# Weight loads on ScalarE's queue, weight preparation a step earlier, att ahead of key in two steps, and the last two sums tile by tile

## The chip, the cores and the metric

The kernel runs on one core of a Trainium2 chip. The metric is the device time of one execution in microseconds (us). The engines are TensorE (PE), VectorE (DVE), ScalarE (ACT), GpSimd (POOL) and SyncE (SP). Each takes its own instructions in order, and they meet at semaphores. Besides them there are DMA queues, which SP and POOL start transfers on, and after the change ACT too.

## The reference

One layer over an image batch `x` of 4 x 128 channels x 128 x 128 pixels; a token is the 128 channels of one pixel.

```python
x = x + conv_ref(_ln_c(x), ...)            # both orientations of the image, which give the same tokens
#   t = ln(t; g0, b0)
#   t = t + silu(ln(t; g1, b1)) @ W_out.T                      "att"
#   y2 = ln(t; g2, b2);  wht = y2 @ W_whiten.T
#   k = relu(wht @ W_key.T) ** 2;  kv = k @ W_value.T          "key", "value"
#   r = sigmoid(wht @ W_recep.T);  t = t + r * kv              "recep"
t = tokens(x)
t = t + ffn(ln(t), router_w, router_b, expert_w, expert_b)     # 8 experts, softmax gates of the best 2
return from_tokens(t)
```

Everything is fp32 (some products are split into a high and a low part).

## The kernel before

The tokens are cut into 128 groups of 512 (four tiles of 128). A software pipeline takes one group through seven stages. In step s, group s is normalised for the first time (t0), group s-1 goes through z1, silu and att to t1, group s-2 through z2 and the keys, group s-3 through value to x1, group s-4 through z3, the router and the eight experts, and groups s-5 to s-7 are summed over the experts and stored. Steps 0 to 8 and the last ones are written out one by one, and those between run in a loop of four steps; the change touches written-out steps alone. Each engine has a function `step` that issues its part in a fixed order, and a dictionary handed to `run_steps` says ahead of which step a preparation is run.

What the prediction's steps follow:

- **Loads.** SP issues everything: the identity, x of group 0 (four DMAs a group, L328), the rows g0, b0 and wout, x of group 1, four columns, whiten, key and recep (together "mix"), the expert and router weights, wvalue, and then x of group 2, which waits until group 0's x has been transposed. ACT waits for mix ahead of its first step.
- **First group.** DVE's `prepare_first` transposes x (L712), doubles the rows (L655 to L657, after the rows have landed), takes statistics, and POOL raises the variance to the power -1/2 (L938). DVE then makes `centred` (L717) and t0 (L740), takes t0's statistics, and POOL's L920 gives rstd for up to three rows of statistics at once, L923 the shift. ACT normalises z1 and z2 (L555) with them, PE transposes these (L413), and ACT takes silu (L591).
- **Weight preparation.** `prepare_mix` stands ahead of step 2 on PE and DVE. PE multiplies whiten by key and recep (L398, L399), DVE copies and scales (L666 to L670), PE takes column means (L402, L403), and DVE makes `full`, mix_hi and mix_lo (L672 to L678). Inside it PE also makes the experts' means (L389 to L392), and DVE adds them (L682, L683). PE's `prepare_mix` ends with waits for mix_lo and for these sums. DVE's `prepare_experts`, ahead of step 3, splits the expert weights (L689, L691).
- **A step on PE** (L424 to L544): transpose z3; value tile 0; transpose z2; value tiles 1 to 3; router (L461); transpose z1; four key products (L379 to L381); att (L499), which waits for silu; recep (L507); the experts.
- **A step on ACT**: z3_hi and z3_full; z2_hi; normalise z1; z2_full, which waits for DVE's z2_lo (L753); silu; relu and square of the four key blocks; gate_tanh (L614), which waits for recep; normalise z3; the experts' tile 1 weighted (L636); normalise z2.
- **The end.** The eight expert results of a group are added by POOL's DMAs, transposed by DVE (L842) and stored by SP (L365, four DMAs). For groups 126 and 127 PE adds and transposes at once, 36 transposes into one bank (`turn_sum`, L420), ACT copies the bank to `y_out` (L620), and SP stores it in four DMAs (L361). Group 126 has its sum in step 132, after the experts of group 127; group 127 in step 134, into the same bank `turn_b` and the same half of `y_out`. SP stores 126, then 125 (through POOL and DVE), then 127.

## Time and profile before

| | |
|---|---|
| median of 3 runs | 2065.64 us (2061.57 to 2066.1) |
| the profiled execution: its time | 2064.78 us |
| its span, first to last instruction | 2062.9 us |
| PE, DVE, ACT, POOL busy, share of the span | 98%, 92%, 89%, 55% |
| mean granted TensorE clock | 0.993 of full speed |

A time in the text is a moment counted from the span's start, unless it is called a duration. A row of the timeline gives its start, its duration, the engine, the line, the operation, and what it wrote and read; in brackets stands the idle time of the engine before it and what ended it.

### The profile page before, as it was taken

To read this page: it belongs to the slowest core of one execution; us is meant where nothing else is said; L and a number is where in the kernel's file an instruction comes from. 1 tells how busy PE (TensorE), PEld (TensorE's weight loads), DVE (VectorE), ACT (ScalarE), POOL (GpSimd) and SP (SyncE) were. 2 spreads that over 40 slices of the span, in tenths; PEclk is the share of its full clock that TensorE was granted. 3 is DMA by queue.
4 is the path that set the end of the run, shared out by engine and by line. 5 is a ranking of instruction groups with operands and counts; after the bars stand their busy time and mean duration, and the time that the engine had idled before them with its cause. 6 is when DMAs were issued, how large, how long until landed. Compare 5 with 4: busy or idle time off the path is not lost.

```text
span 2062.9 us, 49194 instructions
## 1 busy us (share of the span) xinstructions
PE 2016.7 (98%) x13404; PEld 1759.6 (85%) x13404; DVE 1905.3 (92%) x6162; ACT 1838.8 (89%) x4484; POOL 1128.3 (55%) x1554
## 2 busy tenths in 40 slices
PE   4999999999999999999999999999999999999998
PEld 2888888888888888888888888888888888888887
DVE  5799999999999999999999999999999999999975
ACT  2899999999999999999999999999999999999984
POOL 1355555555555555555555555555555555555552
PEclk8999999999999999999999999999999999999999
DMA  2399999999999999999999999999999999999987
GB/s 67 64 176 187 185 188 187 180 190 188 181 190 186 180 189 189 181 190 185 183 186 191 182 186 189 183 184 190 184 184 189 186 182 189 184 183 190 184 158 147
DMA packets 241032, 366.88 MB, mean 178 GB/s; under 512 B 27363, under 2 KB 159715, under 8 KB 224868
## 3 DMA queue, kind: packets, MB, share of 16 engines
q0 software_dynamic: 91008, 297.84, 75.6%
q1 hardware_dynamic: 149988, 68.63, 14.6%
q8 instruction: 15, 0.25, 0.0%
q14 instruction: 21, 0.17, 0.0%
HBM read 35.01 MB, written 33.55 MB: 33 GB/s over the span
## 4 chain that ended last, share of the span: by engine, by line
PE 96%; ACT 1%; DVE 1%; issue 1%; POOL 1%; DMA 0%; SPq 0%; DVEq 0%; ACTq 0%; POOLq 0%
PE psum L442 22%; PE psum L379 17%; PE psum L381 17%; PE psum L380 17%; PE psum L413 9%; PE psum L499 6%; PE psum L507 5%; PE psum L461 2%; ACT z L555 0%; POOL rstd L920 0%; DMA wout<-in_w_out_t 0%; ACT weighted L636 0%; DVE bn L696 0%; PE psum L420 0%; DVE centred L717 0%
## 5 line engine op out<-in xcount | busy, mean ns | idle before, releaser
L832 DVE TENSOR_TENSOR weighted<-psum,gates 128x1024 f32<-128x1024 f32 x384 | 465.5, 1213 | 46.4 <-PE psum L381 31.5
L442 PE MATMUL psum<-wvalue,squared 128*128 128x128 f32 x4096 | 502.6, 276 | 0.0
L442 PEld LDWEIGHTS psum<-wvalue,squared 128*128 128x128 f32 x4096 | 481.0, 193 | 0.1
L555 ACT ACTIVATE z<-t,shift,rstd 128x128 f32<-128x128 f32 x1024 | 425.0, 512 | 13.8 <-POOL shift L923 10.6
L379 PE MATMUL psum<-exp_hi,z_hi 128*128 128x512 f32 x1024 | 415.9, 406 | 1.3 <-DVE weighted L832 1.0
L879 POOL DMA_DIRECT2D weighted<-weighted x378 | 406.1, 1074 | 4.9 <-issue 4.8
L381 PE MATMUL psum<-exp_hi,z_lo 128*128 128x512 f32 x1024 | 404.5, 395 | 0.0
L380 PE MATMUL psum<-exp_lo,z_hi 128*128 128x512 f32 x1024 | 404.4, 395 | 0.0
L920 POOL TENSOR_TENSOR rstd<-var_eps,minus_half 128x12 f32<-128x12 f32 (+1 forms) x129 | 290.1, 2248 | 163.4 <-DVE var_eps L706 163.4
L598 ACT ACTIVATE relu<-psum 128x512 f32<-128x512 f32 x512 | 304.1, 594 | 16.6 <-PE psum L381 3.0
L603 ACT ACTIVATE squared<-relu 128x512 f32<-128x512 f32 x512 | 307.9, 631 | 0.0
L636 ACT ACTIVATE weighted<-psum,gates 128x128 f32<-128x128 f32 x1024 | 278.1, 382 | 30.8 <-PE psum L381 30.8
L413 PE MATMUL psum<-ident,z 128*128 128x128 f32 x1536 | 239.6, 279 | 36.6 <-ACT z L555 29.9
L900 POOL TENSOR_TENSOR paced<-minus_half 128x1 f32<-128x1 f32 x132 | 43.8, 333 | 389.7 <-DMA weighted<-weighted 384.5
L413 PEld LDWEIGHTS psum<-ident,z 128*128 128x128 f32 x1536 | 178.8, 142 | 79.9 <-issue 52.0
L381 PEld LDWEIGHTS psum<-exp_hi,z_lo 128*128 128x128 f32 x1024 | 193.4, 189 | 45.4
L379 PEld LDWEIGHTS psum<-exp_hi,z_hi 128*128 128x128 f32 x1024 | 193.8, 189 | 41.5 <-DVE weighted L832 1.4
L380 PEld LDWEIGHTS psum<-exp_lo,z_hi 128*128 128x128 f32 x1024 | 193.7, 189 | 39.5
L555 ACT ACTIVATE z<-x,shift,rstd 128x128 f32<-128x128 f32 x512 | 210.9, 497 | 2.2 <-POOL shift L912 2.2
L379 PE MATMUL psum<-z_hi,mix_hi 128*128 128x512 f32 x512 | 212.8, 416 | 0.0
L910 POOL TENSOR_TENSOR rstd<-var_eps,minus_half 128x4 f32<-128x4 f32 x128 | 133.8, 1045 | 140.6 <-DVE var_eps L706 140.4
L381 PE MATMUL psum<-z_hi,mix_lo 128*128 128x512 f32 x512 | 202.6, 396 | 0.0
(95 smaller groups left out, 3707.5 us busy)
## 6 DMA issues: line engine op xcount, KB each, us to landing
weighted<-weighted POOLq DMA_DIRECT2D x126, 1024.0 KB, 8.8
weighted<-weighted POOLq DMA_DIRECT2D x126, 512.0 KB, 6.1
x_in<-in_x SPq DMA_DIRECT2D x512, 64.0 KB, 3.2
t<-x_tok POOLq DMA_DIRECT2D x128, 256.0 KB, 5.9
out<-y_out SPq DMA_DIRECT2D x512, 64.0 KB, 1.6
weighted<-weighted POOLq DMA_DIRECT2D x126, 256.0 KB, 6.6
weighted<-x POOLq DMA_DIRECT2D x126, 256.0 KB, 3.8
raw_exp<-in_expert_w SPq DMA_DIRECT2D x1, 512.0 KB
```

Source lines behind the costliest of these rows:

```text
L379: pe.matmul(dst, lhs_hi, rhs_hi, start=True, stop=False)
L380: pe.matmul(dst, lhs_hi, rhs_lo, start=False, stop=False)
L381: return pe.matmul(dst, lhs_lo, rhs_hi, start=False, stop=True)
L413: last = pe.transpose(dst[:, i * P:(i + 1) * P], src_tile(i), ident[:])
L442: last = pe.matmul(value[:, t * C:(t + 1) * C], squared[:, j, t * P:(t + 1) * P], wvalue[:, j, :], start=(j == 0), stop=(j == HB - 1))
L555: last = act.activation(dst[:, t, :], src[:, t, :], ACT.Identity, bias=shift[:, row, t:t + 1], scale=rstd[:, row, t:t + 1])
L598: act.activation(relu[:, j, :], hidden[j][:], ACT.Relu).then_inc(relu_ready, 1)
L603: act.activation(squared[:, j - 1, :], relu[:, j - 1, :], ACT.Square).then_inc(squared_ready, 1)
L636: last = act.activation(weighted[:, q, e, t * C:(t + 1) * C], expert_pairs[t % PAIRS][:, e * C:(e + 1) * C], ACT.Copy, scale=gates[:, t, e ...
L832: dve.tensor_tensor(weighted[:, q, :, t * C:(t + 1) * C], expert_pairs[t % PAIRS].rearrange("p (e c) -> p e c", e=E), gates[:, t, :].unsqu ...
L879: pool.dma_start(weighted[:, slot, 0:n].rearrange("p e t -> p (e t)"), weighted[:, slot, n:2 * n].rearrange("p e t -> p (e t)"), accum_op= ...
L920: pool.tensor_tensor(rstd[:, lo:hi], var_eps[:, lo:hi], minus_half[:, 0:hi - lo], ALU.pow).then_inc(rstd_t_ready, 1)
```

## The change

- SP loads x of group 0, then the identity, x of group 1 and x of group 2. The fifteen weight loads go to ACT's queue, ahead of its first step: rows, whiten, key, recep, columns, experts, wvalue. Behind them ACT runs a Silu on one column, then waits for mix as before.
- DVE's `prepare_first`: the statistics of x come ahead of the doubling of the rows, and x of group 1 is transposed after `centred` of group 0.
- `prepare_mix` moves ahead of step 1 on PE and DVE, without the experts; `prepare_experts` ahead of step 2 on both, with the experts' means, their sums and the split on DVE; PE waits there for mix_lo and the sums.
- In steps 2 and 3 PE runs att ahead of the keys. In step 2 ACT normalises z1 ahead of z2_hi.
- `turn_sum` goes tile by tile (0, 2, 1, 3), each after its own weighted tile. It runs in step 131 for group 126, ahead of the router of group 127 and into `turn_a`, and in step 132 for group 127, into `turn_b`. ACT's copies and SP's stores keep their steps; each store is one DMA, with a semaphore of its own.

```diff
+ATT_FIRST = (2, 3)
+SUM_ORDER = (0, 2, 1, 3)
...
         @block.sync
-            load(ident[:], identity, ident_loaded)
             load_x(0, 0)
-            load(g0_row[:], ln0_g.unsqueeze(0).to_broadcast([P, C]), rows_loaded)
...
+            sp.dma_start(ident[:], identity).then_inc(ident_loaded, 16)
             load_x(1, 1)
...
                     if direct(g):
                         sp.wait_ge(last_y_ready, lasts(place))
-                        for i in range(QUADS):
-                            rows = slice(i * BLOCK, (i + 1) * BLOCK)
-                            sp.dma_start(out_groups[rows, g // PER_IMAGE, g % PER_IMAGE, :], y_out[rows, 1 - k, :]).then_inc(y_stored[1 - k], 16)
+                        sp.dma_start(out_groups[:, g // PER_IMAGE, g % PER_IMAGE, :], y_out[:, 1 - k, :]).then_inc(last_y_stored, 16)
...
         @block.tensor
             def prepare_experts():
                 pe.wait_ge(experts_loaded, 16 * EXPERT_LOADS)
-                pe.wait_ge(t1_ready, 1)
+                pe.wait_ge(silu_ready, 1)
...
-                prepare_experts()
                 pe.wait_ge(scaled_ready, 1)
...
+            def turn_sum(dst, g, done):
+                slot = g % UNROLL
+                for n, i in enumerate(SUM_ORDER):
+                    wait_weighted(pe, g, i)
+                    tok = slice(i * P, (i + 1) * P)
+                    for e in range(E + 1):
                         last = pe.matmul(dst[:, tok], weighted[:, slot, e, tok] if e < E else x1[:, slot, i, :], ident[:],
...
+                if isinstance(s, int) and s - 5 in (GROUPS - 2, GROUPS - 1):
+                    turn_sum((turn_a, turn_b)[s - 3 - GROUPS], s - 5, last_y_turned)
...
+                if isinstance(s, int) and s in ATT_FIRST:
+                    multiply_att()
+                    multiply_key()
+                else:
+                    multiply_key()
+                    multiply_att()
...
-                    turn_sum(turn_b, g % UNROLL, last_y_turned)
...
-            run_steps(pe, step, {2: prepare_mix, 4: await_experts})
+            run_steps(pe, step, {1: prepare_mix, 2: prepare_experts, 4: await_experts})
...
         @block.scalar
+                if isinstance(s, int) and s == 2:
+                    normalise_z1()
+                    split_z2()
+                else:
+                    split_z2()
+                    normalise_z1()
...
-                    act.wait_ge(y_stored[1 - k], load_count(place - 2, 1 - k))
+                    if lasts(place) == 1:
+                        act.wait_ge(y_stored[1 - k], load_count(place - 2, 1 - k))
+                    else:
+                        act.wait_ge(last_y_stored, 16)
...
+            load(g0_row[:], ln0_g.unsqueeze(0).to_broadcast([P, C]), rows_loaded)
+            load(b0_row[:], ln0_b.unsqueeze(0).to_broadcast([P, C]), rows_loaded)
+            load(wout[:], w_out_t, rows_loaded)
+            load(whiten[:], w_whiten, mix_loaded)
...
+            load(wvalue[:], w_value_t.rearrange("(j p) c -> p j c", p=P), experts_loaded)
+            act.wait_ge(constants_ready, 1)
+            act.activation(warmed[:], minus_half[:, 0, 0:1], ACT.Silu)
             act.wait_ge(mix_loaded, 16 * MIX_LOADS)
...
         @block.vector
+            def prepare_experts():
                 dve.wait_ge(expert_means_done, 1)
...
                 turn_x(0, 0, 0)
-                prepare_rows()
                 dve.wait_ge(x_tok_ready, 1)
                 pair_statistics(x_tok[:, 0], X).then_inc(bn_ready, 1)
+                dve.wait_ge(constants_ready, 1)
                 dve.wait_ge(bn_ready, 1)
                 moments_to_rows(slice(X, X + 1), var_eps_ready)
+                prepare_rows()
+                make_centred(0, 0)
                 turn_x(1, 1, 1)
-                make_centred(0, 0)
...
-            run_steps(dve, step, {0: prepare_first, 2: prepare_mix, 3: prepare_experts})
+            run_steps(dve, step, {0: prepare_first, 1: prepare_mix, 2: prepare_experts})
```

## Rows read from the trace of the kernel before

**Rows 1.** Busy time by stretch, one step; instructions in brackets, then clock, DMA share, GB/s.

```profile
84.92:100.47 15.55, 15.55 (x107) 13.60 (x105) 14.26 (x47) 14.31 (x36) 6.90 (x10) 1.00 0.52 106
```

**Rows 2.** Timeline, 0 to 20 us: start, duration, engine, line, operation [idle before].

```profile
1.22 1.85 SPq L328 DMA_DIRECT2D x_in<-in_x  x4
4.67 0.71 DVE L712 STREAM_TRANSPOSE x_tok<-x_in 128x512 f32<-128x512 f32 x1 [4.67 <-DMA x_in<-in_x]
...
8.40 0.23 DVE L655 TENSOR_SCALAR g_row<-g_row 128x128 f32<-128x128 f32 x1 [3.01 <-DMA wout<-in_w_out_t]
...
10.11 1.03 POOL L938 TENSOR_TENSOR rstd<-var_eps,minus_half 128x4 f32<-128x4 f32 x1 [8.50 <-DVE var_eps L706]
...
11.17 1.14 DVE L717 SCALAR_TENSOR_TENSOR centred<-x_tok,neg_mean,g_row 128x128 f32<-128x128 f32 x4 [0.60 <-POOL rstd L938]
...
15.17 1.64 POOL L920 TENSOR_TENSOR rstd<-var_eps,minus_half 128x8 f32<-128x8 f32 x1 [4.03 <-DVE var_eps L706]
...
17.17 1.28 ACT L555 ACT_TABLE_LOAD   x1 [17.17 <-POOL shift L923]
17.32 0.71 DVE L712 STREAM_TRANSPOSE x_tok<-x_in 128x512 f32<-128x512 f32 x1 [2.23 <-DMA x_in<-in_x]
```

**Rows 3.** Busy time by stretch: PE, PEld, DVE, ACT, POOL, clock, DMA share, GB/s.

```profile
10.00:17.00 7.00, 0.00 (x0) 0.00 (x0) 4.43 (x15) 0.00 (x0) 2.78 (x3) 1.00 0.90 228
...
44.00:46.00 2.00, 2.00 (x7) 1.55 (x7) 0.00 (x0) 1.82 (x4) 0.00 (x0) 0.55 0.00 0
...
66.00:68.00 2.00, 1.50 (x9) 1.21 (x8) 1.83 (x7) 1.59 (x5) 0.30 (x2) 0.57 0.33 90
```

**Rows 4.** Timeline, 22 to 49 us: steps 1 and 2.

```profile
22.26 2.07 PE L499 MATMUL psum<-wout,silu 128*128 128x128 f32 x8 [0.91 <-ACT silu L591]
...
26.22 2.27 POOL L920 TENSOR_TENSOR rstd<-var_eps,minus_half 128x12 f32<-128x12 f32 x1 [9.13 <-DVE var_eps L706]
...
29.70 0.68 DVE L666 COPY merged<-psum 128x512 f32<-128x512 f32 x1
...
33.00 0.75 DVE L672 SCALAR_TENSOR_TENSOR full<-merged,cols,psum 128x512 f32<-128x512 f32 x1 [1.77 <-PE psum L403]
...
35.12 1.28 DVE L682 TENSOR_TENSOR full_exp<-psum,raw_exp 128x512 f32<-128x512 f32 x2
...
36.57 1.08 PE L413 MATMUL psum<-ident,z 128*128 128x128 f32 x4 [3.61 <-issue]
...
45.87 1.05 PE L499 MATMUL psum<-wout,silu 128*128 128x128 f32 x8
...
48.82 2.29 POOL L920 TENSOR_TENSOR rstd<-var_eps,minus_half 128x12 f32<-128x12 f32 x1 [17.09 <-DVE var_eps L706]
```

**Rows 5.** Timeline, 52 to 69 us: steps 3 and 4.

```profile
52.97 1.22 DVE L691 TENSOR_TENSOR exp_lo<-full_exp,exp_hi 128x1024 fp32r<-128x1024 f32 x1
53.13 1.11 PE L413 MATMUL psum<-ident,z 128*128 128x128 f32 x4 [4.22 <-ACT z L555]
...
63.24 0.60 ACT L614 ACTIVATE gate_tanh<-psum 128x512 f32<-128x512 f32 x1
...
68.11 1.12 PE L413 MATMUL psum<-ident,z 128*128 128x128 f32 x4 [0.61 <-ACT z L555]
```

**Rows 6.** Timeline of PE, DVE, ACT and SP, the last 22 us.

```profile
2041.52 0.43 PE L461 MATMUL psum<-z_full,full_rout 128*32 128x128 f32 x8 [1.57 <-ACT z_full L568]
...
2049.55 3.65 PE L420 MATMUL psum<-ident,weighted 128*128 128x128 f32 x32
...
2054.29 0.71 DVE L842 STREAM_TRANSPOSE y_out<-weighted 128x512 f32<-128x512 f32 x1 [3.32 <-DMA weighted<-x]
...
2056.08 2.34 SPq L365 DMA_DIRECT2D out<-y_out  x4
...
2058.84 0.60 ACT L620 ACTIVATE y_out<-psum 128x512 f32<-128x512 f32 x1 [4.56 <-DMA out<-y_out]
2059.46 1.73 SPq L361 DMA_DIRECT2D out<-y_out  x4
```

More of the change, by code:

```diff
@@ L188, in metaformer_layer @@
         paced = sb("paced", [P, 3, UNROLL])
+        warmed = sb("warmed", [P, 1])
         y_out = sb("y_out", [P, SLOTS, TOKENS])
@@ L414, in turn @@
                 last.then_inc(done, 1)
-            def turn_sum(dst, slot, done):
-                for e in range(E + 1):
-                    for i in range(TILES):
-                        tok = slice(i * P, (i + 1) * P)
+            def turn_sum(dst, g, done):
[4 more added lines that the diff above has]
+                    for e in range(E + 1):
                         last = pe.matmul(dst[:, tok], weighted[:, slot, e, tok] if e < E else x1[:, slot, i, :], ident[:],
-                                         is_transpose=True, start=(e == 0 and i == 0), stop=(e == E), skip_group_check=True)
+                                         is_transpose=True, start=(e == 0 and n == 0), stop=(e == E), skip_group_check=True)
                 last.then_inc(done, 1)
@@ L488, in step, with multiply_key @@
-                g = s - 1
-                if live(g):
-                    wait_for(pe, silu_ready, g)
-                    if isinstance(g, int) and g == 0:
-                        pe.wait_ge(rows_doubled, 1)
-                    if live(s - 5):
-                        wait_weighted(pe, s - 5, 2)
-                    else:
-                        wait_for(pe, t1_ready, s - 2)
-                    for t in range(TILES):
-                        last = pe.matmul(att[:, t * C:(t + 1) * C], silu[:, t * P:(t + 1) * P], wout[:], start=True, stop=True)
-                    last.then_inc(att_done, 1)
+                def multiply_key():
+                    wait_for(pe, z2_lo_ready, s - 2)
+                    for j in range(HB):
+                        g = s - 2
+                        if live(g):
+                            if j == 1:
+                                wait_first(pe, (logits_ready, s - 4, 1, 0), (relu_ready, s - 3, HB, 0))
+                            elif live(s - 5):
+                                wait_weighted(pe, s - 5, 3 if j == 0 else 1)
+                            else:
+                                wait_for(pe, relu_ready, s - 3, HB)
+                            if j == 2:
+                                wait_for(pe, gated_kv_ready, s - 3)
+                            cut = slice(j * P, (j + 1) * P)
+                            split_product(hidden[j][:], mix_hi[:, cut], mix_lo[:, cut], z2_hi[:], z2_lo[:]).then_inc(key_done, 1)
@@ new lines, in multiply_att @@
+                def multiply_att():
+                    g = s - 1
+                    if live(g):
+                        wait_for(pe, silu_ready, g)
+                        if isinstance(g, int) and g == 0:
+                            pe.wait_ge(rows_doubled, 1)
+                        if live(s - 5):
+                            wait_weighted(pe, s - 5, 2)
+                        else:
+                            wait_for(pe, t1_ready, s - 2)
+                        for t in range(TILES):
+                            last = pe.matmul(att[:, t * C:(t + 1) * C], silu[:, t * P:(t + 1) * P], wout[:], start=True, stop=True)
+                        last.then_inc(att_done, 1)
@@ L508, in step @@
                     last.then_inc(recep_done, 1)
-                place = s - 7
-                g = y_group(place)
-                if live(place) and direct(g):
-                    wait_weighted(pe, g, SCALAR_TILE)
-                    wait_weighted(pe, g, TILES - 1)
-                    pe.wait_ge(z3_lo_ready, count(GROUPS - 1))
-                    if lasts(place) > 1:
-                        pe.wait_ge(last_y_ready, lasts(place) - 1)
-                    turn_sum(turn_b, g % UNROLL, last_y_turned)
                 g = s - 4
```

84 lines of the change are left out of this document (35 added, 49 removed).

## The prediction

> **What bounds the kernel now.** I read the page first: PE is busy for 98% of the span. Then the chain of waits, which says whether that share is the limit: from about 68 us to the last experts it runs through PE almost alone. Then the busy times by stretch: in a full step PE is busy for all of its 15.55 us, and ACT and DVE for about 14.3 [rows 1]. The looped steps are untouched, so nothing is to be had there. What is left is the head, in which PE waits for others, and the tail after the last expert product. These I read row by row from the timeline, because each has its own limit at each moment.
>
> In the head the reader is to see four waits. DVE sits 3.01 us for the rows of the first norm while x is already there [rows 2]. DVE's mix preparation, 29.70 to 35.12, and the sums behind it hold PE's transpose of z2 until 36.57, and PE's idle time before it is 3.61 [rows 4]. In step 2 att comes behind all the keys, starts at about 45.9, and the next power on POOL, 48.82, follows from it; POOL had been idle for 17.09 us [rows 4]. The same again in step 3, up to the z2 transpose of step 4 at 68.11 [rows 5]. In the tail the two sums stand behind the last expert product, one after the other, and the second copy waits 4.56 us for the first store to land [rows 6].
>
> **The head, step by step.** I follow one moment at a time, give its time after the change and, in brackets, its shift.
>
> First power. x of group 0 is issued ahead of the identity, 0.47 us sooner (the four issues take 1.85, so one takes 0.46) [rows 2]. The weights now land beside it, so I count 0.4: x is there at 4.3. From x to the power took 10.11 - 4.67 = 5.44, of which 3.01 was the wait for the rows and about 0.5 their doubling; the other 1.9 stays: power at 6.2. Rows: ACT issues three loads from 0.75, the last at 1.7; the last one took 4.3 us to land when SP issued it, so they are there at 6.0 and doubled at about 6.7. The power's result comes 1.06 later (10.11 to 11.17), at 7.25, so the doubling costs nothing as long as the rows land by 6.7; each microsecond after that is lost in full. From `centred` to the next power took 15.17 - 11.17 = 4.0; x of group 1 is now transposed inside it, 0.7. Second power: 11.95 (-3.2).
>
> z1 of group 0. Power 1.64 and shift take 1.9, so ACT normalises at 13.9 and ends at 15.6; the table load of 1.28 that stood here is gone [rows 2]. But PE now stands in the mix preparation, and that waits for DVE, which makes `centred` of group 1 first, from 13.65 to 14.8. From the first copy to the end of PE's means took 33.00 - 29.70 = 3.3, to the end of mix_lo 35.12 - 29.70 = 5.4 [rows 4]. So PE transposes z1 at 18.1, and DVE is free at 20.2. The warm-up of ACT's table is thus worth nothing here: its cover is the 2.5 us between 15.6 and 18.1. Without that cover it would be worth 1.3.
>
> Power of step 1. From the z1 transpose to att's start took 2.0, from att's start to the power 26.22 - 22.26 = 3.96 [rows 4]. DVE must first make t0 and statistics of group 1 (1.9 us, from 20.2 to 22.1), which just fits. Power: 24.1 (-2.1). Of the 3.2, 1.1 went to the mix work that is now inside this chain.
>
> z2 transpose of step 2. Power and shift take 2.55, z2 on ACT 1.65, ready at 28.35. PE also waits for the experts' sums: DVE makes `centred` of group 2 until 27.6 and the sums (1.28 and a short one) until 28.95. PE at 29.0 (-7.6): the mix preparation no longer stands in front. ACT normalises z1 of group 1 until 30.0, PE transposes it by 31.2. Then a new wait: the split of the expert weights (1.9, of which exp_lo is 1.22 [rows 5]) and t0 of group 2 (1.1) are ahead of z2_lo on DVE, so z2_lo ends at 32.7, and z2_full is ahead of silu on ACT. Silu ends at 34.1.
>
> Power of step 2. att at 34.1 instead of about 45.9, in front of the keys. PE has been idle for some 3 us, so I take the slow time of eight such products, 2.07, not 1.05 [rows 4]. To the power again 3.96: 38.1 (-10.7).
>
> z2 transpose of step 3. It does not get all of this. ACT normalises z2 only behind gate_tanh, and that is behind keys and recep. Keys from 36.1; twelve products took 5.1 us at the low clock and 2.8 at the full one (chain of waits: 0.43 and 0.23 each). The clock was granted at 0.50 when the work of step 2 began before and rose late in the stretch 44 to 46, whose mean is 0.55 [rows 3], some 5 us into dense work. So I take the keys as ending at 40.3, recep at 41.2, the last square at 41.9, gate_tanh at 42.5, z2 at 44.15. PE: 44.2 (-8.9). If all of it is at the full clock, the power decides: 38.1 + 2.55 + 1.65 = 42.4 (-10.7). All slow: 45.5 (-7.6).
>
> z2 transpose of step 4. Before, 15.0 us after the last one [rows 5]. Now att precedes the keys and must wait for silu, about 0.8 of PE idle, and takes 0.9, so keys, recep, squares and gate_tanh (before: 63.24 to 63.84) end 1.7 later. z3 and z2 follow on ACT, 3.2: 67.1 + 1.7 = 68.8 in the old times, 0.7 worse than 68.1, since the power no longer decides. Against that, PE's transposes and values ran at the low clock for 3 us in step 3, which costs 1.3 and is likely gone, as PE is idle there for only about 2 us instead of 4.2. I take -8.7, between -6.9 (no clock gain, keys slow) and -11.5. From here the old order of work and the old cold stretch in step 4 (clock 0.57 in 66 to 68 [rows 3]) follow in both kernels, and PE is the bound, so the shift stays. **Head: -8.7.**
>
> **The tail**, in the old times. The sum of group 126 takes 3.9 (36 transposes, 32 of them 3.65 [rows 6]) and now starts at 2039.8 in PE's idle time; its four tiles are ready by about 2040.8. It runs until 2043.7, so the router starts 2.2 later than 2041.5. It keeps PE at work, and the experts of group 127, which ran partly at half clock before (7.4 us), should take 5.6: they end at 2049.7, as before. If they stay slow, 1.8 later. The sum of 127 goes tile by tile behind DVE and ends near 2053.7, and its copy at 2054.3 instead of 2059.4. The wait for the first store is no limit any more: that copy is made at about 2049.8. Next in line is another chain: group 125, summed by POOL's DMAs, is transposed at 2054.29 in any case, until 2055.0. SP then issues its four stores (1.9 to 2.3) and behind them the one of 127, at about 2057.2; before, the last issue started at 2060.8 and the span ended 2.1 later. One DMA of four times the size may take longer: with 2.1 to 3.4, 2059.3 to 2060.6 against 2062.9. **Tail: -3.1**, between -2.1 and -4.2; the copies' 5 us are not to be had, because POOL's chain takes their place.
>
> Sum: -11.8, from 2064.78 for the profiled execution to 2053.0. That execution lies 0.86 under the median of the three; I forecast 2053.4. With the bounds of both parts: -9.0 to -15.7, 2049.1 to 2056.6.
>
> **The rivals.** (a) The loads get in each other's way. Between 10 and 17 us the DMA engines were at a share of 0.90 [rows 3], and x of group 2, issued from 12.2, was used at 17.32 [rows 2]. It is issued from about 5 now, with the expert weights beside it, and DVE transposes it ahead of `centred` of group 1 and the mix preparation. It must be there by about 12.1. About 1.9 to 2.2 MB are to come by then; at 228 GB/s from 2 us on that is 10.4 to 11.6, so it just holds. If it comes at 17.3 as before, mix starts at 19.9 instead of 14.8: 5.1 lost, 2058.5. The Trainium skill ("DMA: Bandwidth & Descriptors", section "Issuing engines are not separate DMA queues") says that DMAs of all issuing engines run on the same 16 DMA engines and interleave, so that a second issuing engine saves the issue time alone. By that rule this rival gains weight; how much of the share is interleaving no row of this trace shows. Chance 0.13.
>
> (b) The change only pays in the tail: ACT's fifteen issues take longer than SP's. At 0.46 to 0.59 each (1.85 and 2.34 for four [rows 2, 6]) ACT is free at 9 to 11, with the table load. It has to be by 16.4, where an issue takes 0.95. At 1.6 each it is free at 26, 9.7 are lost of the head, and only the tail's 3 stay: about 2063, no change that can be measured. No issue row is near that. Chance 0.07.
>
> (c) Slower: the same mechanism from 2.0 us an issue on, where 16 us are lost: 2069. A longer wait for mix or the rows acts likewise. Chance 0.04.
>
> **How the numbers follow.** The forecast has 0.76, (a) 0.13, (b) 0.07, (c) 0.04. About 0.2%, 4.1 us, is what a measurement can tell here, as the three runs themselves span 4.5. Faster: forecast and (a), 0.89. Same 0.07, slower 0.04. The range takes the forecast's own bounds, a little on the low side for the clock's chance, and (a): 2048.5 to 2059.
>
> **What would show it.** In the profile after: the power of L938 at 6 to 7 and no wait for the rows in front of `centred`; the mix copies at about 15; z2's transposes in steps 2, 3 and 4 near 29, 44 and 59; att of step 2 near 34 and of step 3 ahead of the keys; then full steps of 15.5. At the end a POOL-bound tail: the last issue of SP behind the stores of group 125, and ACT's last copy 3 us before it. The prediction is wrong if DVE waits for x of group 2 or for the rows, if ACT normalises z1 of group 0 later than 16, or if a full step changes from 15.5.

## The result and the profile after

The change takes 2060.78 us (median of 20 runs, 2058.47 to 2063.25) against 2065.87 for the kernel before in the same series (20 runs, 2061.57 to 2067.92): ratio 0.9978, 95% interval 0.9971 to 0.9985, that is -5.1 us. Forecast was -12 and a range of 2048.5 to 2059: the direction was right, the size was not, and the time lies outside the range. The profiled execution of the change took 2062.01 (span 2060.2; before 2064.78 and 2062.9).

The stretch that repeats is unchanged. The row that answers to [rows 1] is one full step (columns as there):

```profile
83.62:99.17 15.55, 15.55 (x107) 13.62 (x105) 14.27 (x47) 14.33 (x36) 6.90 (x10) 1.00 0.52 105
```

PE is busy in all of its 15.55 us, so what the change did lies in the head and in the tail. One untouched step between them differs in the two profiles all the same. In step 126, written out behind the loop, PE waits 2.6 us for ACT in both (until 1971.97 before, until 1970.57 after), and after the change the granted clock, third figure from the end, then falls to 0.50:

```profile
1972.00:1974.00 2.00, 2.00 (x6) 1.62 (x5) 0.00 (x0) 1.47 (x4) 0.93 (x2) 0.50 0.94 166
```

Before, the clock stayed at 1.00 there. From router to router it took 18.19 us before and 19.76 after. PE has this wait in all 17 profiles of this document and the clock falls behind it in 11, so the 1.6 us are not shown to be the change's doing; they make it look worse in this pair of profiles. The timeline of the head, all engines but PE, answers to [rows 2] (start, duration, engine, line, operation, idle before):

```profile
0.74 0.42 ACTq L544 DMA_DIRECT2D g_row<-in_ln_g  x1
0.75 1.81 SPq L330 DMA_DIRECT2D x_in<-in_x  x4
...
8.00 0.71 DVE L732 STREAM_TRANSPOSE x_tok<-x_in 128x512 f32<-128x512 f32 x1 [8.00 <-DMA x_in<-in_x]
...
10.01 1.15 POOL L959 TENSOR_TENSOR rstd<-var_eps,minus_half 128x4 f32<-128x4 f32 x1 [8.41 <-DVE var_eps L726]
...
11.28 1.14 DVE L737 SCALAR_TENSOR_TENSOR centred<-x_tok,neg_mean,g_row 128x128 f32<-128x128 f32 x4 [1.01 <-POOL rstd L959]
...
16.02 1.64 POOL L941 TENSOR_TENSOR rstd<-var_eps,minus_half 128x8 f32<-128x8 f32 x1 [4.87 <-DVE var_eps L726]
...
18.04 1.65 ACT L549 ACTIVATE z<-t,shift,rstd 128x128 f32<-128x128 f32 x4 [7.65 <-POOL shift L944]
```

x of group 0 is issued earlier than before, at 0.75, and is used later: at 8.00, where the kernel before had it at 4.67 [rows 2]. The rows of the first norm are there in time (DVE no longer waits for them), so the first power is where it was, 10.01 against 10.11, and the second is 0.85 later, 16.02 against 15.17. The wait of 3 us moved from the rows to x. The chain of waits begins with it (start, length, what ended last):

```profile
2.13 5.84 DMA x_in<-in_x
```

PE's timeline over the next stretch answers to [rows 4]:

```profile
12.34 2.05 PE L375 MATMUL psum<-keyrecep,whiten 128*128 128x512 f32 x2 [12.34 <-DMA cols<-in_ln_b]
...
20.45 2.08 PE L378 MATMUL psum<-scaled,over_c 128*128 128x512 f32 x2 [5.64 <-DVE scaled L690]
...
22.75 1.06 PE L400 MATMUL psum<-ident,z 128*128 128x128 f32 x4
24.68 2.08 PE L493 MATMUL psum<-wout,silu 128*128 128x128 f32 x8 [0.87 <-ACT silu L594]
26.55 1.92 PE L387 MATMUL psum<-raw_exp,less_over_c 128*128 128x512 f32 x2
28.39 2.07 PE L388 MATMUL psum<-exp_bias,over_c 1*128 1x512 f32 x2
...
37.02 1.94 PE L400 MATMUL psum<-ident,z 128*128 128x128 f32 x8 [1.50 <-issue]
41.91 2.07 PE L493 MATMUL psum<-wout,silu 128*128 128x128 f32 x8 [2.95 <-ACT silu L594]
```

The experts' means run from 26.55 to 35.5, 9.0 us (two halves, of which one is shown, and the router's). One product of 128x512, two instructions in the trace, takes 1.9 to 2.1 here; in the kernel before and in runs shown below it takes 1.0 to 1.1. I read this as TensorE at 1.2 GHz against 2.4. The reading is from durations: the column of the granted clock says 1.00 until 63.9 us in this profile, although the distance from one key product to the next falls from 0.43 to 0.23 at about 46.8. Where the column does say 0.50, in rows_distinct from 28 to 40 us, the eight instructions of z2's turn and of att take the same 2.08 as att here. So z2 of step 2 is turned at 37.02, not at the 29.0 of the forecast (36.57 before [rows 4]). Att of step 2 does come ahead of the keys, at 41.91 against 45.87, but z2 of the next two steps is turned at 52.28 and 67.86, against 53.13 and 68.11 [rows 5]. The z3 turn of step 5, with which the steady pace begins, stands at 83.46 against 84.76: in these two profiles the head has brought 1.3 us.

The tail, timeline of PE, DVE, ACT and SP, answers to [rows 6]:

```profile
2039.54 0.60 PE L400 MATMUL psum<-ident,z 128*128 128x128 f32 x4
2039.98 1.04 PE L409 MATMUL psum<-ident,weighted 128*128 128x128 f32 x8
...
2049.55 0.65 ACT L626 ACTIVATE y_out<-psum 128x512 f32<-128x512 f32 x1
...
2054.22 0.60 ACT L626 ACTIVATE y_out<-psum 128x512 f32<-128x512 f32 x1 [4.03 <-PE psum L409]
2055.00 0.71 DVE L863 STREAM_TRANSPOSE y_out<-weighted 128x512 f32<-128x512 f32 x1 [3.48 <-DMA weighted<-x]
2055.74 1.77 SPq L352 DMA_DIRECT2D out<-y_out  x4
2057.55 0.44 SPq L348 DMA_DIRECT2D out<-y_out  x1
```

The last copy is made at 2054.22 (forecast 2054.3), the chain through POOL's DMA ends at 2055.71, and SP issues the last store at 2057.55 (forecast 2057.2). From the last z3 turn to the end of the span it is 20.64 us; before, 23.55 (2039.35 to 2062.9): -2.9, forecast -3.1. The experts of group 127 took 5.7 (2044.36 to 2050.1) where they had taken 7.2, as forecast, with the sum of group 126 in PE's idle time ahead of them. Head and tail make -4.2, the spans differ by -2.7, and the steps between took 1956.1 instead of 1954.6, which step 126 accounts for.

### The profile page after: what moved, and what is told of

It is laid out like the page before. It is cut to its first block, busy times and chain, and to the rows that moved or that the text cites. A ratio compares the mean times of both kernels' runs of the same rounds, so it can differ in the third digit from the quotient of the medians.

```text
span 2060.2 us, 49185 instructions
## 1 busy us (share of the span) xinstructions
PE 2020.4 (98%) x13404; PEld 1761.2 (85%) x13404; DVE 1905.9 (93%) x6162; ACT 1837.6 (89%) x4484; POOL 1126.3 (55%) x1554
## 4 chain that ended last, share of the span: by engine, by line
PE 96%; issue 1%; DVE 1%; DMA 1%; ACT 1%; POOL 0%; SPq 0%; POOLq 0%; DVEq 0%; ACTq 0%
PE psum L431 22%; PE psum L367 17%; PE psum L369 17%; PE psum L368 17%; PE psum L400 9%; PE psum L493 6%; PE psum L508 6%; PE psum L453 2%; DMA weighted<-weighted 0%; DMA x_in<-in_x 0%; ACT z L549 0%; PE psum L388 0%; PE psum L387 0%; DVE centred L737 0%; DMA weighted<-x 0%
## 5 line engine op out<-in xcount | busy, mean ns | idle before, releaser
L549 ACT ACTIVATE z<-t,shift,rstd 128x128 f32<-128x128 f32 x1024 | 425.0, 512 | 17.6 <-POOL shift L944 14.4
```

The lines of the kernel that those rows point to most:

```text
L549: last = act.activation(dst[:, t, :], src[:, t, :], ACT.Identity, bias=shift[:, row, t:t + 1], scale=rstd[:, row, t:t + 1])
```

## The experiments

Each run is compared with the kernel before on the same chip in the same series. A result gives the median in us, its ratio to the kernel before with the 95% interval, and the difference of the medians. The medians of the kernel before were 2065.01 (tail_only to att_never), 2065.04 (rows_on_chip to array_kept_busy), 2065.73 (busy_to_step_4, busy_key_first, weights_late, one_queue) and 2064.56 (busy_key_first_2, busy_weights_late, change_kept_busy). At the end of this section a table holds three moments of every profile. One caution goes with it: tail_only has the head of the kernel before, and its profile still reaches step 5 2.8 us sooner, as its key products of step 2 come to full clock some 2.6 us earlier; and its span is then only 1.7 under that of the kernel before, tail included. A moment of one profile tells causes of 3 us and more, or a shift that begins at a place of its own and holds.

**The tail alone** (kernel before, with the end of the change: sums tile by tile from the last z3 turn on, one store for each).

```
-  turn_sum(turn_b, g % UNROLL, last_y_turned)     # behind the last experts
+  turn_sum((turn_a, turn_b)[s - 3 - GROUPS], s - 5, last_y_turned)   # behind the value
```

> The kernel before with the end of the change alone: the two last sums tile by tile, in steps 131 and 132, stored in one DMA each. Theory A (the prediction's tail was right, and the head gives little): span from the transpose of z3 of group 127 to the end 20.6 us instead of 23.55, so -2.9 of the time, about two thirds of the change's gain; POOL's chain for group 125 ends last. Theory B (the whole measured gain of 5.1 sits in the tail, the head gives nothing): -5. Theory C (the sum ahead of the router is paid back): less than 1.

2063.13 (11 runs), 0.9989 [0.9980, 0.9998]: -1.9. The tail is worth 2 to 3 us, as its profile (-2.9) and this median say (the interval is 0.4 to 4.1); the head of the change has to answer for the rest.

**ACT's loads held back until x is there.**

```
+  act.wait_ge(x_loaded[0], 64)
   load(g0_row[:], ln0_g.unsqueeze(0).to_broadcast([P, C]), rows_loaded)
```

> The change, with ACT waiting until x of group 0 has landed before it issues its first load. Theory A (the loads on ACT's queue keep x of group 0 back, 8.00 instead of 4.67): x is transposed at 4.2 to 4.7; the rows land at about 8.5 and the first norm's centred starts near 9.2 instead of 11.3, the second power near 14 instead of 16.0, and all moments up to step 2 come 2 earlier: time 2 to 3 under the change's. Theory B (x is late for another reason, such as its place ahead of the identity or the start of the queues): x stays at 8. Theory C (the loads' volume decides anyway): x is early, but the mix weights land after 15 and the second power is no earlier than 16.

2061.62 (10 runs), 0.9979 [0.9970, 0.9988], no different from the change, and so theory C, with x early and the second power no earlier (17.06). DVE's timeline and POOL's first power:

```profile
4.31 0.71 DVE L733 STREAM_TRANSPOSE x_tok<-x_in 128x512 f32<-128x512 f32 x1 [4.31 <-DMA x_in<-in_x]
...
6.32 1.03 POOL L960 TENSOR_TENSOR rstd<-var_eps,minus_half 128x4 f32<-128x4 f32 x1 [4.72 <-DVE var_eps L727]
...
11.78 0.23 DVE L677 TENSOR_SCALAR g_row<-g_row 128x128 f32<-128x128 f32 x1 [5.61 <-DMA wout<-in_w_out_t]
```

With no weight load beside it x is there at the forecast's 4.3 and the power at 6.3 (forecast 6.2). So the loads of the second queue are what holds x. But now the three loads of the rows take until 11.78: the wait is put off, not gone.

**Two loads with 128 different rows.** This run loads the first norm's rows from the identity matrix, so its first norm is not the reference's. Bytes and number of transfers stay; only that 128 partitions no longer read one and the same row of 512 bytes changes.

```
-  load(g0_row[:], ln0_g.unsqueeze(0).to_broadcast([P, C]), rows_loaded)
-  load(b0_row[:], ln0_b.unsqueeze(0).to_broadcast([P, C]), rows_loaded)
+  load(g0_row[:], identity, rows_loaded)
+  load(b0_row[:], identity, rows_loaded)
```

> The change, with the two rows that are broadcast to 128 partitions from one 512-byte row loaded instead from the identity matrix, the same size from 128 different rows; the values of the first norm's rows are thus not the reference's. Theory A (the broadcasts read one address 256 times, and x's packets stand behind them in the DMA engines): x of group 0 is transposed at 4.7 to 5.5 instead of 8.0. Theory B (two queues issuing at once, or the volume, hold x back, whatever the addresses): x stays near 8.

2055.87, in a single execution. Its DMA view for the first 20 us (tenths of busy share and GB/s, each figure half a microsecond; then the issues, with KB and the median us from issue to landing):

```profile
DMA  0000988959999877999999999500235510000000
GB/s 0 0 0 31 269 252 251 262 93 341 358 220 175 151 152 177 258 285 320 274 195 198 230 231 157 116 9 0 62 112 156 147 48 0 0 0 0 0 0 0
...
x_in<-in_x SPq DMA_DIRECT2D x20, 64.0 KB, 2.8
...
g_row<-in_identity ACTq DMA_DIRECT2D x1, 64.0 KB, 2.5
```

The same view of the change:

```profile
DMA  0001444336789999999999999965877600024551
GB/s 0 0 0 52 114 85 81 72 55 122 190 251 315 285 184 205 186 181 180 151 179 239 275 274 241 180 95 108 190 173 168 161 15 0 0 87 116 137 150 35
...
x_in<-in_x SPq DMA_DIRECT2D x20, 64.0 KB, 4.4
...
g_row<-in_ln_g ACTq DMA_DIRECT2D x1, 64.0 KB, 3.6
wout<-in_w_out_t ACTq DMA_DIRECT2D x1, 64.0 KB, 5.9
```

From 2 to 4.5 us, with the same transfers on the queues, the change moves 55 to 114 GB/s at a busy share of 0.3 to 0.4; with distinct rows it is 250 to 270 at 0.8 to 0.9 until 4.0, and x has landed by 4.77. So it is not volume that delays x, nor the number of loads: it is the two broadcasts, which read one row 128 times, and x beside them goes slowly too. Why such a read is slow stays open; at a busy share of 0.3 to 0.4 the DMA engines were not full. In the kernel before the broadcasts came behind x of group 0, and the same view showed them, besides DVE's wait of 3.01, at 43 to 47 GB/s and a share of 0.1 from 4.5 to 6.5 us:

```profile
DMA  0001545421111369722549747999899999500044
GB/s 0 0 0 42 163 121 139 138 81 45 45 43 47 92 195 257 150 18 27 114 37 369 248 118 196 330 324 254 232 252 225 183 217 200 99 2 0 0 132 129
```

With distinct rows the moments of the forecast nearly come back:

```profile
4.77 0.71 DVE L732 STREAM_TRANSPOSE x_tok<-x_in 128x512 f32<-128x512 f32 x1 [4.77 <-DMA x_in<-in_x]
...
6.78 1.15 POOL L959 TENSOR_TENSOR rstd<-var_eps,minus_half 128x4 f32<-128x4 f32 x1 [5.18 <-DVE var_eps L726]
...
12.79 1.64 POOL L941 TENSOR_TENSOR rstd<-var_eps,minus_half 128x8 f32<-128x8 f32 x1 [4.86 <-DVE var_eps L726]
...
22.44 1.02 PE L387 MATMUL psum<-raw_exp,less_over_c 128*128 128x512 f32 x2
...
30.41 2.08 PE L400 MATMUL psum<-ident,z 128*128 128x128 f32 x8 [3.15 <-DVE full_rout L706]
35.30 2.08 PE L493 MATMUL psum<-wout,silu 128*128 128x128 f32 x8 [2.81 <-ACT silu L594]
```

Forecast were 4.3, 6.2, 11.95, z2 at 29.0 and att at 34.1. In this execution the means found the full clock (1.02); the code ahead of them is the change's, so that part is luck.

**The order of att and key undone.**

```
-  ATT_FIRST = (2, 3)
+  ATT_FIRST = ()
```

> The change with key ahead of att in all steps, as before. Theory A (att first gains in step 2 and loses a part in step 3): the z2 transpose of step 3 at 55 to 56 instead of 52.3, that of step 4 at 69 to 71 instead of 67.9, time 1.5 to 3 over the change's, so about 2063. Theory B (ACT's queue decides both, so the order on PE is worth nothing): z2 of step 4 within 0.7 of 67.9 and the time within 1 of the change's.

2061.09 (12 runs), 0.9982 [0.9972, 0.9993]: -3.9, the same as the change, as theory B says. Its moments can't be set against the change's: up to att of step 2 the code is the same, but its means took 1.02, and z2 of step 2 was turned at 33.97, 3.0 earlier, though x came 0.3 later.

**The rows spread on the chip**: two loads of one row of 512 bytes, and two PE products of one partition that copy them to all 128.

```
-  load(g0_row[:], ln0_g.unsqueeze(0).to_broadcast([P, C]), rows_loaded)
+  load(g0_one[:], ln0_g.unsqueeze(0), rows_loaded)
...
+  pe.matmul(bank[2][:, 0:C], over_c[0:1, :], g0_one[:], start=True, stop=True)
...
-  dve.tensor_scalar(g0_row[:], g0_row[:], 2.0 * (1.0 + EPS) ** -0.5, None, ALU.mult)
+  dve.tensor_scalar(g0_row[:], bank[2][:, 0:C], 2.0 * C * (1.0 + EPS) ** -0.5, None, ALU.mult)
```

> The change, but g0 and b0 are loaded as one row each and spread over the 128 partitions by PE (two products with a column of ones over 128), so that no DMA reads one address 128 times. Theory A (the broadcasts held x of group 0 and everything behind it): x at 4.3 to 4.9, second power near 12.5, z2 of step 2 at 30 to 34 by the clock, time 4 to 6 under the change's, about 2055 to 2057 beside 2065 of the kernel before. Theory B (the look with the rows from 128 addresses was a lucky execution): time within 1.5 of the change's, 2060.

2057.67 (7 runs), 0.9966 [0.9953, 0.9979]: -7.4, where the change has -5.1; that is between the two theories, and the intervals overlap. x is used at 5.20, the second power runs at 13.12 and z2 of step 2 is turned at 34.11, each 2.8 to 2.9 ahead of the change, and so is the z3 turn of step 5, 80.60. The means still ran at the low clock:

```profile
23.64 1.92 PE L390 MATMUL psum<-raw_exp,less_over_c 128*128 128x512 f32 x2
...
34.11 1.94 PE L403 MATMUL psum<-ident,z 128*128 128x128 f32 x8 [1.50 <-issue]
```

**The same with key first** (`ATT_FIRST = ()`).

> The same with key ahead of att in all steps. Theory A (att first is worth nothing in steps 2 and 3 together: from the z2 transpose of step 2 to the z3 transpose of step 5 it takes 45.6 to 48.2 without it and 46.4 to 47.0 with it): time within 1 of the kernel with the rows on chip, on either side. Theory B (it was hidden by the late x only): 2 or more slower than that kernel.

2057.62 (9 runs), 0.9963 [0.9951, 0.9975]: again no difference by the order. The profile is that of its slowest run (2065.41), so its moments say little.

**Half of the experts' means in PE's idle time ahead of the mix means** (rows spread on the chip).

```
+  pe.wait_ge(experts_loaded, 16 * EXPERT_LOADS)
+  half_means(0)
   pe.wait_ge(scaled_ready, 1)
```

> The kernel with the rows on chip, and the first half of the experts' means moved into PE's idle time ahead of the mix means (two of the four pairs of products). Theory A (after x, the experts' means are the next wait in the head when PE's clock is low: 8.8 us against 4.8, and z2 of step 2 waits for them): z2 of step 2 near 30 whatever the clock; the slow executions, 2 to 3 over the others, go, and the median comes down by 0.5 to 1.5. Theory B (the clock's state is no part of the loss): no difference. If the expert weights land late, the mix means are later than 16.5 and it is slower by what that is.

2056.84 (7 runs), 0.9963 [0.9949, 0.9977]. z2 of step 2 comes 3.0 earlier than without it, 31.07, the time only 0.8, which these runs don't tell from nothing. It started at 13.88, when the experts had landed, and pushed the mix means from 17.55 to 17.89. The clock rose within the second half of the means (its last large product takes 1.30), so the gain at z2 need not be the order's alone.

**TensorE kept busy in the first 16 us** (rows spread on the chip): idle products of a constant tile into a bank that nobody reads yet, in PE's waits.

```
+  def spin(n):
+      for _ in range(n):
+          pe.matmul(bank[6][:], over_c[:], keep[:], start=True, stop=True)
...
+  spin(2)                              # from 2.1 us on
...
+  spin(3)                              # behind ident_loaded
...
+  spin(4)                              # behind the merged products
```

> The kernel with the rows on chip, with idle products on a constant tile in PE's waiting times of the first 16 us (2, 3 and 4 of 128x512, into a bank that is not in use). Theory A (PE's low clock up to about 47 us costs up to 4 us at the experts' means and 1 at att): the clock is full by 12 to 16, z2 of step 2 near 29, time 1 to 3 under the rows-on-chip kernel. Theory B (the waits in the head are of other engines whatever the clock): within 0.7 of it. If the idle products run slow they delay the mix means beyond 16.5, and it loses 1 to 3.

2054.69 (6 runs), 0.9954 [0.9938, 0.9970], 3.0 under rows_on_chip of the same series, though the intervals overlap. PE's timeline:

```profile
21.25 1.02 PE L396 MATMUL psum<-raw_exp,less_over_c 128*128 128x512 f32 x2
...
29.63 2.08 PE L409 MATMUL psum<-ident,z 128*128 128x128 f32 x8 [3.57 <-DVE full_rout L722]
```

The means take their 1.02 again, z2 of step 2 stands at 29.63, close to the 29.0 of the forecast. PE waits 3.57 ahead of it, and from there its products are slow once more (2.08 for eight instructions; the granted clock reads 0.50 from 28 to 38).

**And up to step 4**: idle products in the waits of steps 2, 3 and 4 too.

```
   pe.matmul(rout_means, over_c[0:1, :], rout_bias[:], start=False, stop=True)
+  spin(3, 3)
...
+  if isinstance(s, int) and s in (3, 4):
+      spin(1 if s == 3 else 3, 2)      # ahead of the wait for z3
...
+  if isinstance(s, int) and s == 2:
+      spin(3, 2)                       # ahead of att's wait for silu
```

> The run with its array kept busy in the first 16 us, with idle products of the same kind put in later as well: three behind the experts' means and three ahead of the attention's wait in step 2, one and three at the turns of steps 3 and 4. Theory A (what is left of the head's loss is TensorE at 1.2 GHz from 26 to 40 us and from 57 to 64): full clock from about 6 us to the steady state, the z3 turn of step 5 about 2 to 4 us earlier than with the first 16 us alone, and 2 to 4 us less time, 2051 to 2053. Theory B (in those stretches other engines end the waits): within 1 us of it, 2054 to 2056, whatever the clock does.

2051.38 (6 runs), 0.9932 [0.9920, 0.9944]: -14.4, 9 us under the change by differences to the kernel before; only busy_weights_late below is as fast. PE's timeline:

```profile
29.53 0.63 PE L410 MATMUL psum<-ident,z 128*128 128x128 f32 x4 [0.80 <-DVE full_rout L727]
...
34.42 1.16 PE L507 MATMUL psum<-wout,silu 128*128 128x128 f32 x8 [0.69 <-ACT silu L614]
...
42.72 0.66 PE L410 MATMUL psum<-ident,z 128*128 128x128 f32 x4 [0.85 <-ACT z L569]
...
71.47 0.60 PE L410 MATMUL psum<-ident,z 128*128 128x128 f32 x4
```

The products are at full clock from 11 us on, z2 of step 3 is at 42.72 (52.28 in the change), and the z3 turn of step 5 at 71.47, 12 us ahead of the change. The Trainium skill ("TensorE: Matmul & The Clock Gate", section "What's actually happening") puts the cost of coming to full clock under 1% of a typical kernel's span. The 7.0 us between rows_on_chip and this run (-7.4 and -14.4), 0.3%, agree; they hold the later falls of the clock too.

**The same with key first.**

> The kernel with idle products up to step 4, with the key's product ahead of the attention in every step (the change's new order taken back). Theory A (the order in two steps has no price that the waits behind it don't give back): within 1 us of the run with the new order. Theory B (the new order is worth something once TensorE runs at full clock): 1.5 us or more slower than it.

2057.63 (5 runs), 0.9956 [0.9943, 0.9969], 6 us slower. By the numbers that is theory B, but its profile shows another cause beside the order:

```profile
32.95 0.80 PE L371 MATMUL psum<-z_hi,mix_hi 128*128 128x512 f32 x1 [1.97 <-DVE z_lo L795]
...
38.23 2.78 PE L377 MATMUL psum<-keep,over_c 128*128 128x512 f32 x6
40.85 1.05 PE L507 MATMUL psum<-wout,silu 128*128 128x128 f32 x8
```

The idle products of step 2 stood ahead of att in the code and so came behind the keys, in att's way (2.6 us), and PE had waited 1.97 in their stead and did the twelve key products at the low clock (5.3 us, where full clock takes 2.8). Both are faults of the experiment.

**Key first, the idle products where they fill the wait.**

```
   def multiply_key():
+      if isinstance(s, int) and s == 2:
+          spin(2, 2)
       wait_for(pe, z2_lo_ready, s - 2)
```

> The kernel with idle products up to step 4 and with key ahead of the attention in every step, as in the run before it, but with the idle products of step 2 ahead of key's wait, where they fill it, and none ahead of the attention's products. Theory A (the 6 us that the run before it lost were the idle products on the attention's path and the clock that fell ahead of them): back to within 1.5 us of the kernel with the new order, 2050.5 to 2053. Theory B (at full clock the order itself is worth 3 us or more): 2054.5 to 2058.

2054.22 (6 runs), 0.9950 [0.9936, 0.9965]: 4.0 us more than with the new order by differences to the kernel before, just below the range of B and above that of A, and the intervals overlap by a little. Att starts at 35.61 instead of 34.42, PE later waits 3.57 for z2 of step 3, and the clock is low again from 41.5 to 48.3; step 5 is 1.9 later. So once the clock is full, the new order is worth something, 2 to 4 us, part of it through the clock. At the change's own pace no run shows it to be worth anything.

**The weights prepared at their old places** (rows spread on the chip; loads still on ACT's queue).

```
-  run_steps(pe, step, {1: prepare_mix, 2: prepare_experts, 4: await_experts})
+  run_steps(pe, step, {2: prepare_mix, 4: await_experts})     # experts' means inside
...
-  run_steps(dve, step, {0: prepare_first, 1: prepare_mix, 2: prepare_experts})
+  run_steps(dve, step, {0: prepare_first, 2: prepare_mix, 3: prepare_experts})
```

> The kernel with its two broadcast rows spread on the chip, with the preparation of the weights put back to its old places: the mix and the experts' means ahead of step 2, the split of the experts ahead of step 3. Theory A (the earlier preparation is worth what the prediction gave it, 2 to 5 us, as soon as x is no longer late): 2060 to 2063. Theory B (only the earlier x was worth anything): within 1 us of that kernel, 2057 to 2059.

2057.92 (5 runs), 0.9964 [0.9951, 0.9977]: the same as with the early preparation (0.9966). In the two profiles the clock differs: here the experts' means took 1.1 to 1.2, there 1.9 to 2.1. **And with TensorE kept busy up to step 4:**

> The kernel with idle products up to step 4, with the preparation of the weights at its old places (mix and experts' means ahead of step 2, split of the experts ahead of step 3), idle products in the place that this leaves. Theory A (at full clock too the earlier preparation is worth nothing, since the experts' means only move from one side of the wait for the weights to the other): within 1 us of the kernel with the early preparation, 2050.5 to 2052.5. Theory B (the prediction's: at full clock the earlier preparation brings its 2 to 5 us): 2053.5 to 2056.5.

2051.19 (5 runs), 0.9933 [0.9920, 0.9946]: again the same (0.9932). The turns of z1 and z2 and POOL's power of step 1 in this last kernel:

```profile
16.42 1.12 PE L410 MATMUL psum<-ident,z 128*128 128x128 f32 x4 [3.14 <-ACT z L569]
...
22.37 2.27 POOL L963 TENSOR_TENSOR rstd<-var_eps,minus_half 128x12 f32<-128x12 f32 x1 [7.74 <-DVE var_eps L747]
...
32.38 1.07 PE L410 MATMUL psum<-ident,z 128*128 128x128 f32 x8 [1.88 <-issue]
```

With the early preparation the power of step 1 runs at 24.67 and z2 at 29.53. So the preparation costs step 1 2.3 us where it stands early, and step 2 5.2 us where it stands late; the 2.9 us in favour of early are 1.3 at the z2 turn of step 3 (42.72 against 44.04) and at step 5, and in the time nothing that 5 runs show. Theory A holds in the times; a gain of 1 us would be hidden in them. The pair is not at one clock, though: here the granted clock read 0.50 from 16 to 22 us, and att of step 1 took 2.07 where it took 1.16 with the early preparation, so that at full clock early would cost step 1 more than 2.3.

**All loads from one queue** (rows spread on the chip; SP issues x of group 0, identity, rows, x of group 1, mix, experts, then the later x).

```
-  act.dma_start(dst, source).then_inc(loaded, 16)
+  sp.dma_start(dst, source).then_inc(loaded, 16)
```

> The kernel with its two broadcast rows spread on the chip, with all loads issued by SP, in the order x of group 0, rows, x of group 1, mix, experts, then the later x. Theory A (the second queue saves only the time of issuing): x of group 0 where it is or earlier, the mix 1 to 3 us later, and no more than 1.5 us of time. Theory B (the loads themselves run faster from two queues): the experts land 5 us later or more, and 2 us or more of time.

2060.36 (8 runs), 0.9973 [0.9963, 0.9983]: 2.0 slower than with two queues by differences, at the edge of theory B, with intervals that overlap. x of group 0 is used at 4.17, earliest of all, but x of group 2, now issued from 11.52 behind all the weight loads, holds DVE:

```profile
16.15 0.71 DVE L740 STREAM_TRANSPOSE x_tok<-x_in 128x512 f32<-128x512 f32 x1 [3.97 <-DMA x_in<-in_x]
```

and the mix means begin at 20.27 instead of 17.55. So the loss is order of issue; a faster transfer from two queues isn't shown.

**The change itself with TensorE kept busy** in its first 20 us, its late x with it (`spin(3)`, `spin(4)`, `spin(5)` in the places of array_kept_busy).

> The change as it is, its late x of group 0 with it, with idle products on TensorE in its first 20 us (three from the start, four behind the identity's landing, five behind the merged products), so that it comes to the experts' means at full clock. Theory A (the two losses, the late x and the low clock, add): the means take about 4.8 us and not 8.8, z2 of step 2 is turned 2.5 to 3.5 us earlier than at 37.0, and the time is 2057 to 2058.5. Theory B (with x late another wait ends last, and the clock is worth nothing by itself): within 1 us of the change, 2060 to 2061.5.

2058.25 (6 runs), 0.9973 [0.9961, 0.9985]. By the median it is theory A; by the difference to the kernel before (-6.3 against -5.1) it lies between the two; 6 runs don't decide. In the profile the means take 1.02 and 1.12, z2 of step 2 is turned at 32.45, 4.6 ahead of the change, and step 5 is 4.5 ahead.

The moments of all profiles, and the median less that of the kernel before in the same series:

| kernel | x of group 0 used | z2 turn, step 2 | z3 turn, step 5 | time |
|---|---|---|---|---|
| before | 4.67 | 36.57 | 84.76 | |
| change | 8.00 | 37.02 | 83.46 | -5.1 |
| tail_only | 4.88 | 36.02 | 81.99 | -1.9 |
| loads_after_x | 4.31 | 38.05 | 84.45 | -3.4 |
| rows_distinct (one execution) | 4.77 | 30.41 | 77.39 | -9.1 |
| att_never | 8.32 | 33.97 | 79.60 | -3.9 |
| rows_on_chip | 5.20 | 34.11 | 80.60 | -7.4 |
| rows_on_chip_key_first | 5.26 | 34.17 | 82.70 | -7.4 |
| half_means_early | 4.85 | 31.07 | 76.34 | -8.2 |
| array_kept_busy | 5.26 | 29.63 | 76.41 | -10.4 |
| busy_to_step_4 | 5.16 | 29.53 | 71.47 | -14.4 |
| busy_key_first | 4.98 | 29.36 | 77.63 | -8.1 |
| busy_key_first_2 | 4.75 | 29.13 | 73.34 | -10.3 |
| weights_late | 4.87 | 32.52 | 77.90 | -7.8 |
| busy_weights_late | 4.79 | 32.38 | 72.80 | -13.4 |
| one_queue | 4.17 | 33.83 | 81.36 | -5.4 |
| change_kept_busy | 7.97 | 32.45 | 78.95 | -6.3 |

## Why the prediction was wrong

**First power: failed.** "The weights now land beside it, so I count 0.4: x is there at 4.3." It was used at 8.00. Beside the two broadcasts the DMA engines moved 55 to 114 GB/s, a third of the pace with distinct rows. The trace of before had shown their slowness, 3.01 us of DVE's wait for three loads of 64 KB [rows 2] and 43 to 47 GB/s, and the forecast charged x 0.07 us (0.47 less 0.4) for all the loads beside it. The rows missed their time too: wout, issued at 1.68, took 5.9 to land, so they were there at about 7.6, not at 6.0, and past the 6.7 from which the forecast had each microsecond lost; behind the late x this did not show. Rival (a) named the mechanism, loads in each other's way, but at the wrong place (x of group 2, which came without a wait) and by volume; there, 5.1 us lost gave 2058.5. The Trainium skill ("DMA: Bandwidth & Descriptors", section "Issuing engines are not separate DMA queues") says that the DMAs of all issuing engines run on the same 16 DMA engines and interleave; x, used at 8.00 beside ACT's loads and at 4.31 without them, agrees. The rival had a chance of 0.13. The price: 2.9 us from x to step 5 in the profiles, 2.3 in the medians, whose intervals overlap.

**Second power, z1, power of step 1: late by that.** 16.02, 22.75 and 28.79 against 11.95, 18.1 and 24.1, so 4.1 to 4.7 late; the distances between them are right to 0.6. That the table's warm-up is worth nothing held: z1 was normalised by 19.7, and PE stood in the mix means until 22.75.

**z2 of step 2: a term mis-sized.** 29.0 let DVE's sums end last and so took PE's means of the experts as hidden, at the 4.8 us that they took before. In the profiled execution they took 9.0, at the low level, and ended last: another 3.3 late, 8.0 in all. PE was idle from 14.8 to 20.45 ahead of the dense work, and I counted slow products for att and the keys only. Where it was kept busy, z2 came at 29.1 to 29.6 with x early. Not every execution pays this: of the eight profiles with the change's preparation and no idle products two had the means at 1.0 to 1.1, four at 1.9 to 2.1, and two changed midway; what share of the change's 20 runs paid it is not known. **The shift of 7.6 was not the preparation's alone**, as the prediction had it. In the pair of kernels kept busy to step 4 it brings 2.9 at z2 of step 2 and 1.3 a step later, and put back to its old place it costs no time that 5 runs can measure. Of the forecast's head, what the runs bear out is the early x and the full clock: with both (array_kept_busy) the time is -10.4 where the change has -5.1.

**Att first: right at the place, nothing at the end.** Att of step 2 moved ahead by 4.0 against 45.87 (forecast 11.8), z2 of steps 3 and 4 by 0.85 and 0.25 (forecast 8.9 and 8.7), and without the new order the times are the same. The prediction's own sentence, that z2 is normalised behind gate_tanh and so does not get all of it, was the better half of that step: gate_tanh ran at 50.11 and z2 behind it until 52.23. A gain from the order shows only in the pair at full clock, 2 to 4 us.

**The tail: right.** -2.9 against -3.1, by the chain that was named (POOL's DMA, DVE's transpose, four stores, the last store). **The sum:** -1.3 - 2.9 = -4.2 by head and tail of the profiles, -5.1 by the medians, against -11.8. (2053.0 for the profiled execution and 0.86 make 2053.9 for the median, where 2053.4 was stated; that decides nothing.) The range failed at 2059, since both misses had the same sign, and the rival that was nearest lost 5.1 of the head, not the 8.0 of both at z2 of step 2.

## What to carry to other kernels

Before loads move to a second queue, look in the old profile for the one with a long landing or few GB/s: here a broadcast of one short row to 128 partitions slowed what landed beside it, and loading the row once and spreading it with products took 1.2 us of PE's idle time instead. Price each PE block of a start-up stretch at both clocks, by whether PE was idle ahead of it; where it was, idle products in the wait can be worth more than a reordering: here they were worth 3.0 and then 4.0 us by the medians, while without them the reorderings brought nothing that could be measured. And a block that is moved ahead of a chain's first link must be charged there too: here it took 2.3 of the 5.2 us that it saved, where 1.1 had been forecast.

## What the runs showed of the hardware

While two loads of 64 KB read one 512-byte row 128 times, the DMA engines moved 55 to 114 GB/s for 2.5 us, and x, issued beside them on another queue, was used at 8.00; with distinct rows it was 250 to 270 until 4.0, and x was used at 4.77. The moment at which TensorE comes to full clock differs between executions of the same head: the first product of the experts' means took 1.02 in att_never and 1.92 in the change, with the same code up to there. In all six profiles with idle products from 2 us on, the means found the full clock, though in busy_weights_late it had read 0.50 from 16 to 22 us, not long before. In step 126 PE idles for 2.6 us in all 17 profiles; in 11 the granted clock then fell to 0.50, and the step took 19.76 us in the change, where it took 18.19 in the kernel before.
